# Three layers of a graph network: a group's tile adds of the last layer move into the next group

### What does this kernel compute?

```
x0 = layernorm(x)
for l in range(3):
    xr  = einsum('nd,rde->rne', x, W_rel[l])
    agg = segment_sum(xr[edge_type, src], dst)
    x   = relu(agg + x @ W_root[l] + bias[l])
x = x_in + x                                   # residual
# the output stage, on layernorm(x):
acc = exp(log|x| - mx) @ exp(log|w| - mw).T    # each log has + 1e-8 inside
out = sign(sign(x) @ sign(w).T) * exp(log(acc) + mx + mw) + bias
result = x + out
```

### Which lines change?

In the last layer the two adds to the tiles no longer stand at the end of a group. VectorE notes the tile and that a product is owed, and makes the adds (`settle`) in the next group, behind the add of triple 1. The steps of an ended tile move from triples 0, 1, 2 to triples 2, 3, 4; TensorE turns the ended tile behind triple 6 in place of 4 and multiplies it behind triple 8 in place of 6. In all layers the sum of the overhang (the columns of `agg` behind slot 128, added to the first ones) stands ahead of the last third of the one-hots.

```diff
--- before.py
+++ after.py
@@ -27,6 +27,7 @@
 BATCHES = TPG // BATCH
 AHEAD = TPG
 NO_TYPE = 1 << 17
+FIRST_STEP = 2
 META = 12
 X_TILES = (4, 7, 7, 7, 7, 7, 7, 3)
 XCHUNKS = len(X_TILES)
@@ -574,6 +575,9 @@
                             pe.sem_inc(pe_mark, 1)
                             products(seg[k % 3], rows, onehot[:, k // BATCH, :, :], k, k % BATCH, 0 if layer < L - 1 else None).then_inc(seg_ready, 1)
                         pe.sem_inc(pe_mark, 1)
+                        if late and layer == L - 1:
+                            with pe.If(g < late[0]):
+                                multiply_ended(layer, late[1])
                         continue
                     rows_of(layer, g, k)
                     pe.wait_ge(agg_added, n + 1)
@@ -583,10 +587,10 @@
 
                         transform(layer, gg)
                         pe.reg_mov(owed, 1)
-                    if late and k == TPG // 2:
+                    if late and k == (TPG // 2 if layer < L - 1 else TPG - 3):
                         with pe.If(g < late[0]):
                             turn_ended(layer, late[1])
-                    if late and k == TPG - 3:
+                    if late and layer < L - 1 and k == TPG - 3:
                         with pe.If(g < late[0]):
                             multiply_ended(layer, late[1])
                     if layer == 0 and k == TPG // 2:
@@ -1013,6 +1017,10 @@
             dve.reg_mov(extras, 0)
             spread = dve.alloc_register("dve_spread")
             dve.reg_mov(spread, 0)
+            owed = dve.alloc_register("dve_owed")
+            dve.reg_mov(owed, 0)
+            owed_to = dve.alloc_register("dve_owed_to")
+            dve.reg_mov(owed_to, 0)
 
             def make_onehots(g, b):
 
@@ -1048,10 +1056,27 @@
                 if not isinstance(g, int):
                     dve.sem_inc(dve_mark, 1)
 
+            def add_to_tiles(g, first):
+                nc.vector.scalar_tensor_tensor(sums_of(first), out_ps, in_first[:, ds(g, 1)], sums_of(first), ALU.mult, ALU.add)
+                nc.vector.scalar_tensor_tensor(sums_of(first + 1), out_ps, in_second[:, ds(g, 1)], sums_of(first + 1),
+                                               ALU.mult, ALU.add).then_inc(group_done, 1)
+
+            def settle(end):
+
+                with dve.If(dve.snap(owed, min_val=0, max_val=1) > 0):
+                    dve.wait_ge(group_done, end + ((L - 1) * GROUPS + 1))
+                    dve.wait_ge(out_ready, end + ((L - 1) * GROUPS + 1))
+                    dve.sem_inc(dve_mark, 1)
+                    before = nc.s_assert_within(end - 1, 0, GROUPS - 1, skip_runtime_bounds_check_because="a group in front of this one is owed")
+                    add_to_tiles(before, dve.snap(owed_to, min_val=0, max_val=TILES - 1))
+                    dve.reg_mov(owed, 0)
+
             def extra_tiles(layer, g, first, more):
 
                 gg = g + layer * GROUPS
                 with dve.If(more > 0):
+                    if layer == L - 1:
+                        settle(g)
                     groups = dve.snap(spread, min_val=0, max_val=1 << 20)
                     dve.wait_ge(rows_landed, groups + 1)
                     dve.wait_ge(group_done, gg + 2)
@@ -1127,19 +1152,26 @@
                             add_triple()
                         with dve.Else():
                             dve.sem_inc(agg_added, 1)
+                    if k == TPG - 1:
+                        dve.wait_ge(agg_added, n + 4)
+                        held(g)
+                        nc.vector.tensor_tensor(agg[:, half, :, 0:WIN], agg[:, half, :, 0:WIN], agg[:, half, :, P:SLOTS], ALU.add).then_inc(agg_ready, 1)
                     if k % BATCH == BATCH - 1:
                         make_onehots(g + 1, k // BATCH).then_inc(onehot_ready, 1)
-                    if late and k < BATCH:
+                    if layer == L - 1 and k == FIRST_STEP - 1:
+                        settle(g)
+                    if late and 0 <= k - FIRST_STEP < 3:
                         with dve.If(g < late[0]):
-                            if k == 0:
+                            if k == FIRST_STEP:
                                 dve.wait_ge(group_done, late[0] + (layer * GROUPS + 1))
-                            (normalise, magnitudes, scaled)[k](late[1])
-                    if late and k == TPG - 1:
+                            (normalise, magnitudes, scaled)[k - FIRST_STEP](late[1])
+                if layer == L - 1:
+                    if late:
                         with dve.If(g < late[0]):
                             result(late[1])
-                dve.wait_ge(agg_added, g * TPG + (layer * TRIPLES + TPG + 3))
-                held(g)
-                nc.vector.tensor_tensor(agg[:, half, :, 0:WIN], agg[:, half, :, 0:WIN], agg[:, half, :, P:SLOTS], ALU.add).then_inc(agg_ready, 1)
+                    dve.reg_mov(owed_to, first)
+                    dve.reg_mov(owed, 1)
+                    return
                 dve.wait_ge(group_done, gg + 2)
                 if layer == 0:
                     dve.wait_ge(root_ready, gg + 1)
@@ -1148,9 +1180,7 @@
                     dve.wait_ge(root_used, gg + 2)
                 dve.wait_ge(out_ready, gg + 2)
                 held(g)
-                nc.vector.scalar_tensor_tensor(sums_of(first), out_ps, in_first[:, ds(g, 1)], sums_of(first), ALU.mult, ALU.add)
-                nc.vector.scalar_tensor_tensor(sums_of(first + 1), out_ps, in_second[:, ds(g, 1)], sums_of(first + 1),
-                                               ALU.mult, ALU.add).then_inc(group_done, 1)
+                add_to_tiles(g, first)
 
             def link(t, k, ins):
                 ins.then_inc(dve_step, 1)
@@ -1241,10 +1271,12 @@
                     with dve.Fori(start, end) as g:
                         group(L - 1, g, (start + 1, t - 1))
                 with dve.Else():
+                    settle(end)
                     dve.wait_ge(group_done, end + ((L - 1) * GROUPS + 2))
                     dve.sem_inc(dve_mark, 1)
                     tile_end(t - 1)
                 dve.sem_inc(dve_mark, 1)
+            settle(GROUPS)
             dve.wait_ge(group_done, L * GROUPS + 2)
             tile_end(TILES - 1)
```

### Where does the old version spend its time?

How to read it: one execution, slowest core, us unless ns; L and a number is a source line. 1 busy time by engine, 2 the same in 40 slices (tenths; PEclk the granted TensorE clock), 3 DMA queues, 4 the chain that set the end, 5 groups by cost and what they waited for, 6 DMA issues and landing times. The chain is left out here.

```text
span 8032.5 us, 124642 instructions
## 1 busy us (share of the span) xinstructions
PE 4680.7 (58%) x26027; PEld 4242.8 (53%) x26028; DVE 1827.2 (23%) x3531; ACT 629.4 (8%) x850; POOL 4342.1 (54%) x4574
## 2 busy tenths in 40 slices
PE   4556556655565555655555556565665666666565
PEld 3555555555555544555455555454555555555555
DVE  3111211211111211211112121121232232223223
ACT  2000000000000000000000000000000000000000
POOL 4555555555555455555555555545555555555553
PEclk7787777777787877777777777787787787778887
DMA  4222222222222232222222222223322323232222
GB/s 156 81 80 81 80 81 80 81 80 82 78 83 79 70 90 83 82 84 80 83 78 83 84 84 82 82 74 95 87 85 85 86 85 87 85 87 85 86 86 60
DMA packets 313790, 674.81 MB, mean 84 GB/s; under 512 B 95727, under 2 KB 167754, under 8 KB 313386
## 3 DMA queue, kind: packets, MB, share of 16 engines
q0 software_dynamic: 218256, 596.28, 25.8%
q1 hardware_dynamic: 54116, 42.28, 1.8%
q10 hardware_dynamic: 41014, 32.79, 1.3%
HBM read 645.30 MB, written 25.67 MB: 84 GB/s over the span
## 5 line engine op out<-in xcount | busy, mean ns | idle before, releaser
L439 POOL DMA_INDIRECT rows<-node_table,idx x4547 | 4330.8, 952 | 3616.3 <-PE bank L461 1693.8
L461 PE MATMUL bank<-onehot,rows 128*128 128x128 f32 x18188 | 2951.0, 327 | 2282.6 <-issue 935.1
L461 PEld LDWEIGHTS bank<-onehot,rows 128*128 128x128 f32 x18188 | 2800.6, 240 | 2412.2 <-issue 2395.2
L1119 DVE TENSOR_TENSOR agg<-bank,agg 128x256 f32 x1563 | 663.5, 424 | 3998.3 <-PE bank L461 1790.7
L536 PE MATMUL bank<-wrel,agg 128*128 128x256 f32 x5568 | 1374.0, 407 | 333.5 <-issue 234.2
L536 PEld LDWEIGHTS bank<-wrel,agg 128*128 128x128 f32 x5568 | 1126.3, 206 | 544.6 <-issue 377.7
L1019 DVE TENSOR_TENSOR onehot<-bank,key 128x1152 f32<-128x1152 f32 x525 | 708.0, 1349 | 0.9 <-DVEq L1129 0.6
L1151 DVE SCALAR_TENSOR_TENSOR acc<-bank,in_first,acc 128x256 f32 x174 | 84.2, 484 | 2089.1 <-remote 1150.2
L797 ACT COPY agg<-zero_col 128x2304 f32 x174 | 367.3, 2111 | 2382.6 <-remote 948.0
L522 PE MATMUL bank<-ident,x_tile 128*128 128x128 f32 x116 | 37.8, 429 | 536.1 <-DMA x_tile<-node_table 536.1
L522 PEld LDWEIGHTS bank<-ident,x_tile 128*128 128x128 f32 x116 | 17.0, 203 | 549.4 <-issue 549.4
(11 more groups left out here) (149 smaller groups left out, 866.3 us busy)
## 6 DMA issues: line engine op xcount, KB each, us to landing
far_rows<-node_table SPq DMA_DIRECT2D x12020, 1.0 KB
far_rows<-node_table ACTq DMA_DIRECT2D x6156, 1.0 KB
rows<-node_table,idx POOLq DMA_INDIRECT x4547
node_table<-new_x ACTq DMA_DIRECT2D x98, 128.0 KB
x_tile<-node_table SPq DMA_DIRECT2D x58, 128.0 KB
wrel<-in_L_gnn_W_rel_dram SPq DMA_DIRECT2D x6, 1024.0 KB
xres<-in_x_dram ACTq DMA_DIRECT2D x48, 128.0 KB
out_dram<-res ACTq DMA_DIRECT2D x48, 128.0 KB
```

What stands on the lines that cost most here:

```text
L439: pool.indirect_dma_start(rows[:, s:s + D], None, tables[layer % 2], bass.IndirectOffsetOnAxis(ap=idx[:, g * TPG + k, j:j + 1], axis=0),). ...
L461: last = nc.tensor.matmul(to[:, h, :], row, hot[:, hot_k * CH + j, :], start=(j == 0), stop=(j == CH - 1))
L1119: nc.vector.tensor_tensor(window, seg[k % 3].rearrange("p h (r w) -> p h r w", r=R), window, ALU.add).then_inc(agg_added, 1)
```

### How long did it take before?

| | |
|---|---|
| median of 3 runs | 8031.22 us (8028.37 to 8065.63) |
| profiled execution | 8034.3 us, span 8032.5 us |
| mean granted TensorE clock | 0.782 |
| PE busy | 4680.7 us (58%) |
| POOL busy | 4342.1 us (54%) |
| DVE busy | 1827.2 us (23%) |
| ACT busy | 629.4 us (8%) |
| DMA | 674.81 MB, mean 84 GB/s |

### What was expected?

SyncE's row-by-row far-row fetch was taken to bound the last layer, the groups' chain ending nearly with it. Pairs falling from about 88.4 to 83 us, 5.5 us in each of 29, would save 160 us: 7870 us, range 7780 to 7990.

### What happened to the run time?

Slower: a run takes 1.2% more time than it did.

The changed kernel takes 8137.55 us against 8047.99 us for the kernel before on the same chips (medians of 10 runs each): ratio 1.0116, 95% interval 1.0098 to 1.0134. It is 1.2% slower, a small loss but clear of the interval. The profiled executions have spans of 8125.6 and 8032.5 us, 93.1 us apart.

A forecast was written before the change was run, and what follows sets the result against it.

The forecast's parts named there:

- What bounds the layer: Last layer: SyncE's one-by-one fetch of 128 far rows into one buffer sets the pace; the two groups' chain ends nearly together.
- The stall of about 7 us in each group goes away: Last layer: TensorE's 6.92 us idle for VectorE's adds vanishes; 58 groups, 400 us if the groups alone set the pace.
- The lag behind the far rows shrinks: Last layer, odd group's triple 8 to its add: 8.9 us falls towards 3.4, winning 5.5 us in each of 29 pairs.
- SyncE's 79 us a pair stays: Last layer: SyncE's 79 us from fetch start to TensorE taking the rows stays, so the pair becomes about 83 us.
- The other side: Triple 8's 6.8 us idle cannot be hidden, branches and last multiplication cost 1 us a group: about 8090 us; slower, chance 0.05.
- Layers 0 and 1 unchanged: Earlier overhang sum saves one operation before the transform, but layers 0 and 1 wait for far rows, so nothing is counted.

### Why was the prediction wrong?

The main cause: in the last layer SyncE's fetch of 128 far rows sets the pace, and GpSimd's gather instructions beside it slow SyncE down. The kernel before held TensorE, and with it GpSimd, up at the end of each group, and 10.5 of the 53 gathers of a pair of groups fell in the 14.7 us in which SyncE was waiting anyway. With the tile adds deferred GpSimd is not held up there, SyncE waits only 7.4 us, and 50 of the 53 gathers run beside the fetch, which grows from 73.3 to 84.9 us. The pair becomes 92.3 us in place of 88.0. Runs on the changed kernel show the cause: with 33 gathers beside the fetch in place of 50 the fetch took 66.8 us; with the same gathers spaced 1.39 us apart in place of 1.25, by a small extra write behind each, it took 74.7 us, and the whole kernel was 2.1% faster than the kernel before (7817.73 against 7971.85 us on the same chip); and with the tile adds put back at the group's end, and all else kept, the kernel took 8039.96 us.

- **What bounds the layer: right.** SyncE's fetch, row by row into one buffer, was named as the bound, with the two groups' own chain almost as long. With the far rows left out of the kernel before, it took 7996.52 us against 8033.47, so its groups' chain alone gave nearly the same time (86.1 us for two groups against 88.0).
- **The stall of about 7 us in each group goes away: right, but it was priced too high.** TensorE's wait for VectorE's adds between 5600 and 7800 us fell from 316.7 to 36.3 us. The groups alone were to win 7 us each, 400 us in all. With the far rows left out of both kernels the changed one was 223 us faster (7773.22 against 7996.52 us), 3.7 us a group. What takes up the rest was not looked into; the forecast did not use the 400 us.
- **The lag behind the far rows shrinks: right, and well sized.** The time from the far product to the add that frees the buffer was to shrink by 5.5 us a pair. From the far product to the next fetch it shrank by 6.0 us, from 11.1 to 5.1. From the last row issued to the next fetch it was 7.3 us, from 14.7 to 7.4. The gain was counted 29 times, but there are 28 fetches and so 27 steps from one to the next.
- **"SyncE's 79 us a pair stays": wrong, and this step failed.** The time of the fetch was taken from one pair and kept as a constant. It rose by 11.6 us. When the middle gather of each triple was left out of the changed kernel, with all far rows and matmuls in place, the fetch fell from 84.9 us (50 gathers in it) to 66.8 us (33 gathers) and the kernel took 7630.57 us. With gathers of a quarter of the rows, but as many, it took 88.6 us. The row of the trace that could have warned lay in the kernel before: with no gather issued, SyncE issued 10 rows in 3.2 us, so 128 rows would take about 41 us by that pace (128 x 0.32, an estimate without the index loads between them), and the fetch took 73.3. This step alone turned the sign: had the fetch stayed at 73.3 us, the 7.3 us over 27 pairs would be about 200 us and the kernel would have taken some 7850 us, an estimate from these means.
- **The other side, slower at about 8090 us by an idle time that no early arrival hides plus the cost of the branches: wrong mechanism.** It had a chance of 0.05, and that its time lies nearer to the 8137.55 us than the forecast of 7870 is luck. With the branches, the moved steps and the earlier overhang sum kept, and the adds put back at the group's end, the kernel took 8039.96 us, ratio 0.9988 (0.9976 to 1.0001). The idle time was hidden too: the add of the far product starts 3.3 us after the product, in place of 8.9.
- **Layers 0 and 1 unchanged: right.** The last layer's first fetch starts at 5435.2 us before and at 5436.0 us after.

How the 11.6 us split is open. In the kernel before, the fetch of single pairs fits 28.6 us + 1.05 us per gather issued in it, and by that line 7.5 more gathers cost 7.9 us, just above the 7.3 us won on the lag. The other 3.7 us lie above the line, as do the 88.6 us of the run with gathers of a quarter of the rows, which came every 1.17 us; with 1.39 us between them the fetch lies well below it (74.7 us with 48.8 gathers, where the line gives 79.8). So the number and the spacing both count, and a fixed price per gather is only a fit to one spacing. The line is weak by itself: a longer fetch has room for more gathers, in the changed kernel the fetches took from 81.3 to 90.1 us with 50 gathers in each, and its 28.6 us for no gather at all lie below the 41 us of the pace without gathers.

TensorE's mean granted clock went from 0.782 to 0.767. TensorE stood idle for the far rows before nearly every second group, up to 27.2 us at a time. A time that SyncE sets is not explained by a lower clock of TensorE.

The Trainium skill, page "Perfetto Trace Analysis", section "What 'DMA-bound' means", counts a sequencer whose track is solid with DMA issues as a bound of its own, apart from the DMA engines. The trace agrees: the DMA engines are busy 28% of the stretch of the 26 pairs, while SyncE's steps fill 84.9 of 92.3 us.

### What carries over to other kernels?

Before removing a stall, ask what the stalled engines will issue once they run, and beside whom: a stall can be the place where one stream of DMA issues gets out of another's way. Never keep the duration of a long row-by-row fetch constant in a forecast; look at its pace with and without the other issues beside it, and price the overlap. Where such a fetch sets the pace, relieve it first (fewer issues beside it, or issues further apart) and only then shorten the chain beside it: without the fetch the change here won 223 us, beside it it lost 90.

### What did the runs show of the hardware that was not expected?

GpSimd's gathers slow the instruction stream of SyncE itself: the register move of SyncE and its DMA, with medians of 29 and 224 ns in the kernel before, take about 0.71 us each time they are held up, and beside gathers many rows follow one another at steps of some 0.7, 1.4 or 2.1 us in place of the 0.32 us without gathers. The fetch lost 1.06 us for each gather instruction left out (84.9 to 66.8 us for 17 gathers), and gathers of 32 rows cost it no less than those of 128, although GpSimd's own part of each was a little shorter (mean 0.88 against 0.95 us over the last layer). Most surprising is how much a small gap does: 0.14 us more between gathers, 1.39 in place of 1.25, took some 10 us off a fetch of 84.9. Giving one engine an extra instruction made the kernel faster. What the two engines share was not measured.
